# Bias rows padded to 128 rows, one modulation product moved ahead, and three engines' work reordered in a conditioned S5 block

### What is the reference?

```python
# x: (128, 32, 128), cond t: (128, 128); P = 32 complex states
mod = t @ Wm + bm
shift_a, scale_a, gate_a, shift_ff, scale_ff, gate_ff = split(mod, 6)
u = ln(y) * (1 + scale_a) + shift_a
a_y = s5(u)            # x_k = Lam_bar x_(k-1) + B_bar u_k;  2 Re(C x) + D_diag u
y = y + gate_a * a_y
scale_c, shift_c = split(t @ Wc + bc, 2)
y_mod = (ln(y) * (1 + scale_c) + shift_c) * (1 + scale_ff) + shift_ff
h = gelu(y_mod @ W1 + b1)
return y + gate_ff * (h @ W2 + b2)
```

### What was edited?

The bias rows and `D_diag` move from one-row tensors into row 0 of a tensor of 128 rows that VectorE sets to zero first, and the row of ones becomes a 128x128 tensor of ones; the two loads wait for the zeroing. TensorE's order in the front changes, `early_skip` is split in two, the state's shift goes to another PSUM bank, and the order of the work on GpSimd, VectorE and ScalarE changes. W1 is loaded and used as before, in plain float32.

```diff
-        mod_bias = sb("mod_bias", [1, 8 * D])
-        d_row = sb("d_row", [1, D])
-        ones_row = sb("ones_row", [1, 128])
+        rows = sb("rows", [128, 9 * D])
+        ones = sb("ones", [128, 128])
...
+            pool.wait_ge(rows_zeroed, 1)
+            pool.dma_start(rows[0:1, 8 * D:9 * D], D_diag.rearrange("(o n) -> o n", o=1)).then_inc(d_landed, 16)
+            pool.dma_start(rows[0:1, 6 * D:8 * D], bc.rearrange("(o n) -> o n", o=1)).then_inc(bc_landed, 16)
...
             carry_matrices()
+            rstd_of(0, 1)
             second_modulation()
-            rstd_of(0, 1)
             rstd_of(1, 0)
             pool.wait_ge(w_ready, 1)
             skip_tables()
             rstd_of(0, 2)
+            rstd_of(0, 3)
+            rstd_of(1, 1)
+            pool.wait_ge(w_ready, 2)
             shift_x(2)
             scale_skip(2)
-            rstd_of(0, 3)
-            rstd_of(1, 1)
             add_skip(2)
-            shift_x(3)
             rstd_of(1, 2)
             rstd_of(0, 4)
+            shift_x(3)
...
+            dve.memset(ones[:, :], 1.0).then_inc(ones_ready, 1)
+            dve.memset(rows[:, :], 0.0).then_inc(rows_zeroed, 1)
...
             raw1(1)
+            mean1(1)
             state(0, 0)
-            mean1(1)
             state(0, 1)
...
             raw1(2)
+            state(1, 1)
             mean1(2)
-            state(1, 1)
-            split_b2()
             raw1(3)
             mean1(3)
+            split_b2()
             gate_state(1)
...
                 add_ff(i - 1)
+                if i + 4 < NC:
+                    raw1(i + 4)
+                if i + 2 < NC:
+                    state(i + 2, 0)
                 if i + 1 < NC:
                     scale_w(i + 1)
-                if i + 2 < NC:
-                    state(i + 2, 0)
-                if i + 4 < NC:
-                    raw1(i + 4)
...
+            act.wait_ge(rows_zeroed, 1)
+            act.dma_start(rows[0:1, 0:6 * D], bm.rearrange("(o n) -> o n", o=1)).then_inc(bm_landed, 16)
...
             norm1(0)
-            nc.scalar.activation(first_gelu[:, :], ones_row[:, 0:1], ACT.Gelu_apprx_tanh)
             act.wait_ge(d_col_landed, 16)
             nc.scalar.activation(d_diag[:, :], ident[:, :], ACT.Identity, scale=d_col[:, :]).then_inc(d_diag_ready, 1)
+            nc.scalar.activation(first_gelu[:, :], ones[0:1, 0:1], ACT.Gelu_apprx_tanh)
             act.wait_ge(mod_b_in_psum, 1)
...
-            act.wait_ge(cT_zeroed, 1)
-            act.wait_ge(cT_in_psum, 1)
-            for k, rows in enumerate((even, odd)):
-                nc.scalar.activation(cT_pair[rows, k * D:(k + 1) * D], p_y[0][rows, 0:D], ACT.Identity,
-                                     scale=c_sign[rows, :])
-            nc.scalar.copy(b1_col[:, :], p_y[0][:, D:D + NF]).then_inc(cT_ready, 1)
             act.wait_ge(bT_in_psum, 1)
             nc.scalar.copy(bT_odd[:, 1, :], p_t2[:, even]).then_inc(bT_ready, 1)
             nc.scalar.copy(bT[:, :], p_t2[:, 0:2 * R]).then_inc(bT_ready, 1)
+            act.wait_ge(cT_zeroed, 1)
+            act.wait_ge(cT_in_psum, 1)
+            nc.scalar.activation(cT_pair[even, 0:D], p_y[0][even, 0:D], ACT.Identity, scale=c_sign[even, :])
             act.wait_ge(shift_state_in_psum, 1)
-            nc.scalar.copy(shift_state[:, :], p_c[:, 0:NB]).then_inc(shift_state_ready, 1)
+            nc.scalar.copy(shift_state[:, :], p_h[0][:, 0:NB]).then_inc(shift_state_ready, 1)
+            nc.scalar.activation(cT_pair[odd, D:2 * D], p_y[0][odd, 0:D], ACT.Identity, scale=c_sign[odd, :])
+            nc.scalar.copy(b1_col[:, :], p_y[0][:, D:D + NF]).then_inc(cT_ready, 1)
...
             copy_v(1)
-            norm2(2)
             for i in range(1, NC):
                 gelu(0, i)
+                if i + 1 < NC:
+                    norm2(i + 1)
                 gelu(1, i)
...
-                if i + 2 < NC:
-                    norm2(i + 2)
...
-                return pe.matmul(dst, ones_row[:, :], mod_bias[:, first:first + width], start=False, stop=True)
+                return pe.matmul(dst, ones[:, :], rows[:, first:first + width], start=False, stop=True)
...
-                return pe.matmul(dst, mod_bias[:, first:first + D], ones_row[:, :], start=False, stop=True)
+                return pe.matmul(dst, rows[:, first:first + D], ones[:, :], start=False, stop=True)
...
+            def early_skip_shift(c):
+                if c == 0:
+                    pe.wait_ge(d_diag_ready, 1)
+                    pe.wait_ge(modT_ready, 1)
+                else:
+                    pe.wait_ge(y1_ready, c)
+                for j in range(STEPS):
+                    pe.matmul(p_c[:, j * D:(j + 1) * D], shift1T[:, :], d_diag[:, :], start=(j == 0), stop=False)
+
             def early_skip(c, js):
...
                 for j in js:
-                    at = slice(j * D, (j + 1) * D)
-                    pe.matmul(p_c[:, at], uT[:, c, j, :], d_diag[:, :], start=(j == 0), stop=False)
-                    pe.matmul(p_c[:, at], shift1T[:, :], d_diag[:, :], start=False, stop=False)
+                    pe.matmul(p_c[:, j * D:(j + 1) * D], uT[:, c, j, :], d_diag[:, :], start=False, stop=False)
...
-            warm(p_c, 2)
+            warm(p_c, 4)
             pe.wait_ge(lam_landed, 32)
...
-            pe.matmul(p_h[0][:, 2 * D:3 * D], ones_row[:, :], d_row[:, :], start=True, stop=True) \
+            pe.matmul(p_h[0][:, 2 * D:3 * D], ones[:, :], rows[:, 8 * D:9 * D], start=True, stop=True) \
               .then_inc(mod_b_in_psum, 1)
-            warm(p_c, 2)
+            pe.wait_ge(wc_landed, 16)
+            modulation(p_h[1][:, :], 4 * D, 4 * D, bc_landed).then_inc(mod_c_in_psum, 1)
             turn_n(0)
...
-            pe.wait_ge(wc_landed, 16)
-            modulation(p_h[1][:, :], 4 * D, 4 * D, bc_landed).then_inc(mod_c_in_psum, 1)
+            early_skip_shift(0)
             for k in range(2):
                 pe.wait_ge(b_bar_ready, k + 1)
                 last = turn(p_t2[:, k * R:(k + 1) * R], b_bar[:, k, :], R)
             last.then_inc(bT_in_psum, 1)
-            warm(p_c, 1)
+            pe.wait_ge(uT_ready, 1)
+            early_skip(0, [0])
             pe.wait_ge(bT_ready, 2)
...
             state_inputs(0)
-            early_skip(0, [0, 1])
+            early_skip(0, [1])
             state_carried(0)
...
-            warm(p_y[0], 6)
             turn_n(1)
             warm(p_y[0], 4)
+            early_skip_shift(1)
+            warm(p_y[0], 6)
             state_inputs(1)
             turn_w(0)
-            early_skip(1, [0])
             state_carried(1)
+            early_skip(1, range(STEPS))
 
             hidden(0, 0)
+            state_outputs(1)
             hidden(1, 0)
-            early_skip(1, [1, 2, 3])
-            state_outputs(1)
             ff_bias(0)
             feed_forward(0, 0)
+            feed_forward(1, 0)
             turn_n(2)
             hidden(2, 0)
-            feed_forward(1, 0)
+            hidden(3, 0)
             state_inputs(2)
-            hidden(3, 0)
+            feed_forward(2, 0)
             state_carried(2)
-            feed_forward(2, 0)
+            turn_w(1)
+            feed_forward(3, 0)
             state_outputs(2)
             turn_n(3)
-            feed_forward(3, 0)
-            turn_w(1)
```

More of the change, by code:

```diff
@@ L160, in conditioned_s5_block @@
         ones_ready, ones_r_ready, signs_ready = sem("ones_ready"), sem("ones_r_ready"), sem("signs_ready")
+        rows_zeroed = sem("rows_zeroed")
         chain = sem("chain")
@@ L347, in _ @@
             mark(ident, [0]).then_inc(ident_ready, 1)
-            pool.dma_start(d_row[:, :], D_diag.rearrange("(o n) -> o n", o=1)).then_inc(d_landed, 16)
-            pool.dma_start(mod_bias[:, 6 * D:8 * D], bc.rearrange("(o n) -> o n", o=1)).then_inc(bc_landed, 16)
+            pool.wait_ge(rows_zeroed, 1)
+            pool.dma_start(rows[0:1, 8 * D:9 * D], D_diag.rearrange("(o n) -> o n", o=1)).then_inc(d_landed, 16)
+            pool.dma_start(rows[0:1, 6 * D:8 * D], bc.rearrange("(o n) -> o n", o=1)).then_inc(bc_landed, 16)
             pool.dma_start(d_col[:, :], D_diag.rearrange("(n o) -> n o", o=1)).then_inc(d_col_landed, 16)
@@ L431, in mean_var_of @@
                 ins.then_inc(stats_ready[k], 1)
-            dve.memset(ones_row[:, :], 1.0).then_inc(ones_ready, 1)
+            dve.memset(ones[:, :], 1.0).then_inc(ones_ready, 1)
+            dve.memset(rows[:, :], 0.0).then_inc(rows_zeroed, 1)
             for k in range(4):
@@ L703, in _ @@
             act.dma_start(wmod[:, 0:2 * D], Wm[:, 0:2 * D]).then_inc(wmod_a_landed, 16)
-            act.dma_start(mod_bias[:, 0:6 * D], bm.rearrange("(o n) -> o n", o=1)).then_inc(bm_landed, 16)
+            act.wait_ge(rows_zeroed, 1)
+            act.dma_start(rows[0:1, 0:6 * D], bm.rearrange("(o n) -> o n", o=1)).then_inc(bm_landed, 16)
             def norm1(c):
@@ L740, in _ @@
             act.wait_ge(ones_ready, 1)
```

(40 more changed lines are left out.)

### What does the profiler show before the change?

The page is one execution under the profiler, slowest core; times in us unless marked ns, Lnnn a source line. Parts: engine busy times, 40 slices in busy tenths (PEclk is TensorE's granted clock), DMA queues, the critical chain, the costliest instruction groups (busy, mean ns, idle before and its releaser), DMA issues.

```text
span 125.7 us, 1964 instructions
## 1 busy us (share of the span) xinstructions
PE 113.7 (90%) x626; PEld 86.8 (69%) x626; DVE 73.1 (58%) x291; ACT 54.8 (44%) x122; POOL 67.6 (54%) x122
## 2 busy tenths in 40 slices
PE   4999999998999559759997999999999999699980
PEld 4876629976878528457866688786966967467850
DVE  1599901158848884984749677677386666204022
ACT  2308804025182070293549349257654433733240
POOL 6839401704588940599997967979718705300000
PEclk9999999999999999999999999999999999999999
DMA  2678910000000000020010002001000200200202
GB/s 62 177 193 263 301 74 0 0 5 0 0 3 0 0 0 5 3 83 3 0 65 18 0 5 83 0 0 74 15 0 0 83 0 0 86 0 5 83 0 83
DMA packets 4660, 5.57 MB, mean 44 GB/s; under 512 B 1189, under 2 KB 2473, under 8 KB 4650
## 3 DMA queue, kind: packets, MB, share of 16 engines
q1 hardware_dynamic: 4168, 5.25, 12.8%
q10 hardware_dynamic: 290, 0.20, 0.6%
q0 software_dynamic: 192, 0.01, 0.1%
HBM read 3.35 MB, written 2.10 MB: 43 GB/s over the span
## 4 chain that ended last, share of the span: by engine, by line
PE 65%; POOL 15%; DVE 8%; ACT 7%; issue 3%; POOLq 0%; DVEq 0%; ACTq 0%
PE p_y L932 16%; PE p_h L901 14%; POOL rstd L269 6%; PE p_c L875 4%; PE p_c L808 4%; PE p_t L804 4%; PE p_b L838 3%; ACT n L713 3%; PE p_h L811 3%; PE p_h L813 3%; DVE w L607 2%; POOL skip_part L292 2%; ACT n L723 2%; PE p_b L853 2%; PE p_b L854 2%
## 5 line engine op out<-in xcount | busy, mean ns | idle before, releaser
L932 PE MATMUL p_y<-w_sb,h 128*128 128x128 f32 x240 | 32.0, 277 | 3.2 <-ACT h L737 3.2
L737 ACT ACTIVATE h<-p_h,b_col 128x512 f32<-128x512 f32 x32 | 21.2, 680 | 27.8 <-PE p_h L901 27.7
L932 PEld LDWEIGHTS p_y<-w_sb,h 128*128 128x128 f32 x240 | 29.2, 192 | 5.5 <-ACT h L737 4.9
L901 PE MATMUL p_h<-v,w_sb 128*128 128x512 f32 x64 | 30.5, 596 | 0.7 <-ACT v L731 0.7
L901 PEld LDWEIGHTS p_h<-v,w_sb 128*128 128x128 f32 x64 | 11.2, 191 | 8.5 <-issue 7.2
L269 POOL TENSOR_TENSOR rstd<-var_eps,minus_half 128x4 f32<-128x4 f32 x16 | 16.9, 1056 | 0.2
L263 POOL TENSOR_SCALAR var_eps<-mean_var 128x4 f32<-128x4 f32 x16 | 3.8, 237 | 22.4 <-DVE mean_var L430 21.7
L723 ACT ACTIVATE n<-y,norm_bias,rstd 128x128 f32<-128x128 f32 x24 | 9.9, 482 | 13.0 <-POOL norm_bias L274 13.0
L713 ACT ACTIVATE n<-x_sb,norm_bias,rstd 128x128 f32<-128x128 f32 x32 | 13.1, 483 | 0.5 <-POOL norm_bias L274 0.5
L574 DVE TENSOR_TENSOR p_c<-p_c,gate_a 128x512 f32<-128x512 f32 x8 | 5.6, 700 | 11.2 <-PE p_c L875 11.2
L336 POOL TENSOR_TENSOR w<-w_part,shift 128x512 f32<-128x512 f32 x6 | 7.6, 1268 | 5.4 <-DVE w_part L589 5.4
(11 more groups left out here) (207 smaller groups left out, 189.4 us busy)
## 6 DMA issues: line engine op xcount, KB each, us to landing
x_sb<-in_x_dram SPq DMA_DIRECT2D x8, 256.0 KB, 5.8
out_dram<-y SPq DMA_DIRECT2D x7, 256.0 KB, 2.0
w_sb<-in_L_cond_W_dram SPq DMA_DIRECT2D x2, 256.0 KB, 4.7
wmod<-in_L_cond_Wm_dram SPq DMA_DIRECT2D x1, 256.0 KB, 3.7
out_dram<-y SPq DMA_DIRECT2D x2, 128.0 KB, 1.8
wmod<-in_L_cond_Wm_dram ACTq DMA_DIRECT2D x1, 128.0 KB, 2.4
wmod<-in_L_cond_Wc_dram SPq DMA_DIRECT2D x1, 128.0 KB, 3.3
cond_sb<-in_cond_dram ACTq DMA_DIRECT2D x1, 64.0 KB, 1.8
```

Source lines behind the costliest of these rows:

```text
L737: nc.scalar.activation(h[:, c % 2, f, :], p_h[f % 2][:, :], ACT.Gelu_apprx_tanh, bias=b1_col[:, f:f + 1]).then_inc(h_ready, 1)
L901: pe.matmul(p_h[f % 2][:, :], w1_sb[:, tile], v[:, c % RING, :], start=True, stop=True) \
L932: ins = pe.matmul(ff_bank[:, j * D:(j + 1) * D], h[:, c % 2, f, j * NB:(j + 1) * NB], w2_sb[:, f, :], start=False, stop=(f == NF - 1 and j ...
```

### How long did it take before?

| what | value |
|---|---|
| time, median of 3 runs | 127.23 us (126.38 to 127.45) |
| the profiled execution's own time | 127.48 us |
| its span in the trace | 125.7 us |
| TensorE busy | 113.7 us (90%) |
| VectorE busy | 73.1 us (58%) |
| GpSimd busy | 67.6 us (54%) |
| ScalarE busy | 54.8 us (44%) |
| the chain that ended last: TensorE, GpSimd, VectorE, ScalarE | 65%, 15%, 8%, 7% |
| granted TensorE clock, all 40 slices | 9 tenths or more |

### Did it help?

Faster: a run takes 5.6% less time than it did.

The changed kernel takes 119.62 us (median of 4 runs, 119.57 to 121.23) against 127.34 us (126.38 to 127.53): ratio 0.944, with 0.935 to 0.953 as its 95% interval. The profiled execution took 119.61 us. The kernel before ran at two levels of time, 123.5 to 124.2 us in 17 of its 37 runs and 125.8 to 127.8 us in 20: the result and its trace are of the upper one, the experiments' ratios are to the lower one (there the change gains about 4.3 us, not 7.7 us), and what makes the levels is not shown, for no run of the lower one has a trace.

A forecast was written before the change was run, and what follows sets the result against it. TensorE at half speed was taken to bound the kernel until about 24.5 us, after the change VectorE's scalar chain. 127.2 - 7.5 (front) - 2 (second shift) - 1.5 (normalisation, tail) = 116.2 us, range 112.8 to 120.5 us.

The forecast's parts named there:

- The one-row products hold TensorE's clock down: In the front, filling 128 rows in the bias products was to bring full speed near 11 us instead of 24.5 us.
- The front gains 7.5 us: Up to the first state output: it was to end near 18.8 us instead of 26.31 us, a gain of 7.5 us.
- VectorE's scalar chain: In the front, it was to bound next, delivering the input matrix at 14.46 us, not delayed by the padding's memset.
- From the input matrix to the state output: In the front, about 2.6 us of TensorE at full speed and 1.7 us of hand-offs to ScalarE and VectorE.
- GpSimd quiet beside the second shift gains 2 us: At chunk 2's shift, 3.08 us beside GpSimd's wide operations, the new order keeps GpSimd quiet: 2 us gained.
- Normalisation behind the first GELU and the tail gain 1.5 us: In the next chunks' stalls and the tail, about 1.5 us gained, part lost to chunk 2's later skip.
- the last term: Normalisation no longer ahead of each chunk's first GELU: about 1.5 us gained in the next chunks' stalls and the tail.

### Why was the prediction right in its outcome, and where its terms were wrong?

The forecast was 116.2 us, within 112.8 to 120.5 us; the kernel took 119.62 us, 7.7 us less than the median of 127.34 us before (about 4.3 us less than the lower level of its times, 123.9 us). The main cause is the padding: with the bias products on 128 rows and nothing else changed, the kernel took 121.25 us, and its first hidden product came at 27.52 us instead of 33.81 us; with all the reordering but the bias products on one row it took 125.59 us, a ratio of 1.001 to the kernel before.

**The one-row products hold TensorE's clock down: right.** It was forecast that with full rows TensorE would run at full speed from about 11 us instead of 24.5 us; it did from about 11.6 us. With one-row products in the changed order, TensorE was busy all of 9 to 22 us and its granted clock was 0.50 there, the 1.2 GHz level. The Trainium skill, "TensorE: Matmul & The Clock Gate", section "What's actually happening", ties the clock to how busy TensorE has been; the traces agree on two levels (a granted clock of 0.50 and of 1.00), and add that busy is not enough: the kernel before was busy without a gap from 12 to 24 us, its 512-column products took 2.07 us there, and its full-row products of 128 columns took 0.43 us to the next one up to 24 us. Its stretches:

```profile
12.00:18.00 6.00, 6.00 (x15) 3.07 (x14) 3.63 (x17) 3.18 (x10) 1.97 (x8) 1.00 0.67 217
18.50:24.00 5.50, 5.50 (x26) 5.34 (x26) 0.58 (x5) 1.32 (x7) 2.25 (x6) 1.00 0.00 0
```

The granted clock of 1.00 in these two lines is contradicted by those durations; the last section says more. What about a one-row product holds the clock down (the idle rows, or the longer time that each one takes) was not separated.

**The front gains 7.5 us: too much, it gained 4.05 us up to the first hidden product.** The mechanism was right, the term was mis-sized at two places, both in the order of TensorE's list. First, the forecast took VectorE's scalar chain to end at 14.46 us as before. Two warming products added ahead of the products with Lam made it 15.32 us; taking them out again brought 14.46 us back, with the padding's memset still in place, and the first hidden product forward by 0.87 us. From the input matrix to the state output the forecast had 4.3 us, and the trace has 4.56 us. Second, the forecast stopped at the state output (19.88 us, where 18.8 us was said) and took the rest for unchanged. But the change puts ten warming products, 2.2 us, and the skip's shift products, 0.9 us, between the turn of chunk 1 and the turn of the first w, which was ready at 25.69 us and was turned at 28.00 us. In the kernel before, six of the ten stood ahead of the turn of chunk 1, where TensorE would have waited, and the first w, ready at 32.31 us, was turned at 32.54 us:

```profile
27.29 1.61 PE L808 MATMUL p_y<-ident 128*128 128x128 f32 x12
...
32.54 0.60 PE L804 MATMUL p_t<-ident,w 128*128 128x128 f32 x4
```

With three warming products and the shift products ahead of the turn, and the other seven left out, the first hidden product came 2.07 us earlier. With the two warming products ahead of Lam out as well it came at 26.82 us, 6.99 us earlier than before the change and close to the 7.5 us.

**GpSimd quiet beside the second shift gains 2 us: right, but the stretch gained more from a term that was not counted.** The stretch from chunk 0's to chunk 1's first hidden product shrank by 5.39 us. The rows of VectorE split it, the kernel before first and the changed one second:

```profile
38.77 0.69 DVE L582 TENSOR_TENSOR y<-p_c,x_sb 128x512 f32<-128x512 f32 x1
```

```profile
32.42 0.69 DVE L585 TENSOR_TENSOR y<-p_c,x_sb 128x512 f32<-128x512 f32 x1
```

Counted from chunk 0's first hidden product, the state's sum y of chunk 1 started at 4.96 us before and at 2.66 us after the change, which is 2.30 us; from there the second w was done 2.44 us sooner (the shift took 1.14 us instead of 3.08 us, and a wait of 0.40 us for its root was gone), and the remaining 0.65 us lies behind it. So the forecast's own term was about right, and the state work that came earlier was put at nothing. TensorE's old order at the first feed-forward cost 1.3 us of the stretch when put back alone. GpSimd's old order put back alone cost 6.0 us, more than the whole gain, because the root then held VectorE for 2.43 us and TensorE's clock fell behind the wait; the two costs do not add up to the gain.

**Normalisation behind the first GELU and the tail gain 1.5 us: wrong in sign.** From chunk 1's to chunk 3's first hidden product the kernel lost 2.32 us, and behind that it gained 0.68 us. The move itself did help, by 0.87 us there and 0.28 us at the end, as its undoing showed. But a sum of 1.27 us that GpSimd used to do in idle time was put into the list that sets this stretch; in the idle time it gave back 1.45 us. What remains, about 1.7 us, was not settled: the sum y1 of chunk 2 came 7.3 us earlier than before while the first hidden product of chunk 1 came 9.4 us earlier, so the feed-forward may simply have run ahead of the state work that feeds it. No run tested that alone. With the sum in idle time the stretch took 24.31 or 24.32 us in three kernels with different fronts, and the chain through it then ran over VectorE's list (feed-forward sum, statistics, the second state sum) and no longer over GpSimd's.

That the time fell inside the range owes something to luck: the front was put 3.45 us too high and the second w's stretch 3.39 us too low, for unrelated reasons, and these errors nearly cancel, so that the miss of 3.4 us is about the last term.

### What carries over to other kernels?

A product that uses one row of the array keeps TensorE busy but, here, not at full clock: give such a product a full set of rows with zeros, at no extra columns, when it lies among the first products of a kernel. After a change that speeds an engine up, look again at what was placed as filler: warming products that hid in waits may now be on the path, and the waits that they filled may be open. An engine that works its list in order can lose by an urgent operation at the head that is not ready yet: with the state sum ahead of VectorE's ready work (and ScalarE's last normalisation moved in the same run), VectorE idled 3.27 us in each of four chunks, and the kernel took 4.1 us longer.

### What did the runs show of the hardware that was not expected?

- At the same half speed, a 128-column product that alternates with one-row products took 0.72 to 0.73 us to the next one (7.20 to 7.92 us in the chain of the kernel before), against 0.42 us with all rows full (8.28 to 8.70 us in the changed kernel); the 512-column one-row product took 2.00 us where twice the full-speed figure would be 1.71 us. That is some 0.3 us more for each product in such an alternation. At a granted clock of 1.00 such a product took 0.42 us to the next (from 6.5 us in the kernel with the new order on one row), so that figure alone does not tell half speed from full.
- The clock can fall in a short gap: behind an idle time of 1.78 us and a turn that ScalarE paces, the granted clock was 0.63 over 23.8 to 28.4 us in one kernel's profile, and 1.00 in another kernel's profile with the same products up to there. Over all runs of the kernels with this stretch the mean granted clock was under 0.99 in 14 of 20 with this idle time and in 2 of 20 with it filled; the gap and the slow turn behind it were not separated.
- The granted clock of the profile does not show the slow start: it says 1.00 for 18.5 to 24 us of the kernel before, where two passes of a 128x128 product took 0.43 us to the next, and 0.22 us after 24.8 us. In the one-row run, where the clock had risen first, the same level is shown as 0.50.
